# Attention with the value products of four heads side by side, eight heads of exponentials held, and the maxima six heads ahead

### What is the reference?

```python
# l0: 16 heads of 16, causal, with a position term from a running sum of sigmoids
# l1: 16 heads of 8, full: first over 512 tokens (l1a), then over two past sets of 256 (l1r)
s = q @ k.T                        # 512 x 512 for each head
p = exp(s - max(s, over keys))
o = (p @ v) / (p @ ones)           # v and ones: 8 or 16 columns, and one more
# l1r does this for each of the two sets alone and adds the two results
```

### What was edited?

- `rows` run six heads ahead (`LEAD = 6`) and not eight. The maxima of two units can be held (`mx`).
- The bursts and the single matmuls that keep the clock are gone from the loop. In all three attentions one such matmul now stands ahead of each of the eight `rows` matmuls of heads 4 and 5, at the end of the lead.
- GpSimd alone negates the maxima and splits them in three parts, in five instructions in a row. One bf16 matmul turns all three parts at once, and ScalarE copies them once (`keep_maxima`). VectorE has no part in it any more.
- PT and VS hold eight heads (four in l1r). `values(m, part)` takes one key tile of four heads (in l1r of two heads and both sets): four matmuls in a row to the four groups of 32 partitions. One part stands in the loop after each head, for the group of heads before; the parts of the last group follow the loop (16 matmuls, in l1r 8).
- `take`, `turn_out` and `norm` come once for each group as before, one group later; those of the last two groups follow the loop.

```diff
+LEAD = 6
-    KEEP, BURST = (0, 0) if name == "l0a" else (1, 8)
-        mx = s.sb("mx", [P, SETS, UNIT, QT])
+        mx = s.sb("mx", [P, 2, SETS, UNIT, QT])
-        PT = s.sb("PT", [P, 2, COLS])
+        PT = s.sb("PT", [P, HELD, COLS])
...
-                        keep_clock(bank, keepers if i % 2 == 0 else 0)
+                        keep_clock(bank, keepers)
...
-                    pe.wait_ge(mx_copied, u + 1)
+                    pe.wait_ge(mx_split, u + 1)
...
+                    pe.matmul(core.ps[0:PARTS * MXR, 7, 0:P], msplit[:].rearrange("p j n -> p (j n)"), core.ident_bf[:], start=True, stop=True).then_inc(turned, 1)
...
+                def values(m, part):
+                    if part == 0:
+                        if m > 0:
+                            pe.wait_ge(taken, m)
+                        pe.wait_ge(staged, U * (m + 1))
+                        pe.wait_ge(weighed, 2 * U * (m + 1))
+                    for j in range(U):
+                        for k in range(SETS):
+                            kt = ROUNDS * k + part
+                            off, q0, qn = places[kt]
+                            r = 32 * (j * SETS + k)
+                            held = (m * U + j) % HELD
+                            mm = pe.matmul(core.ps[r:r + 32, 6, q0:q0 + qn], VS[:, held, kt, :], PT[:, held, off:off + qn], start=(part == 0), stop=(part == ROUNDS - 1), skip_group_check=True)
...
-                for h in range(2 * UNIT):
+                for h in range(LEAD):
+                    rows(h, keepers=1 if h >= UNIT else 0)
                     if h == UNIT:
                         turn(0, 0)
...
+                for h in range(HEADS):
+                    ahead = h + LEAD
+                    if h % UNIT == 0:
+                        pe.wait_ge(maxima_in, 16 * PARTS * SETS * (h // UNIT + 1))
+                    if ahead < HEADS:
+                        rows(ahead, (0, 1))
+                    weigh(h, 0)
+                    if ahead < HEADS:
+                        rows(ahead, (2, 3))
+                    if ahead % UNIT == 0 and ahead <= HEADS:
+                        turn(turns, outs)
+                        turns += 1
+                    weigh(h, 1)
+                    if h >= U:
+                        values(h // U - 1, h % U)
+                    if h % U == 0 and h >= 2 * U:
+                        turn_out(outs, turns)
+                        outs += 1
+                for part in range(ROUNDS):
+                    values(GROUPS - 1, part)
+                for m in range(outs, GROUPS):
+                    turn_out(m, turns)
...
+                    g.tensor_scalar(mxs[:], flat, -1.0, None, ALU.mult).then_inc(mx_taken, 1)
+                    g.wait_ge(mx_taken, u + 1)
+                    own(g.tensor_copy(msplit[:, 0], mxs[:]))
+                    own(g.tensor_tensor(mrest[:], mxs[:], msplit[:, 0], ALU.subtract))
+                    own(g.tensor_copy(msplit[:, 1], mrest[:]))
+                    g.tensor_tensor(msplit[:, 2], mrest[:], msplit[:, 1], ALU.subtract).then_inc(mx_split, 1)
```

More of the change, by code:

```diff
@@ L556, in weigh, with turn_out @@
                     m.then_inc(scored, 1)
[L558 to L574, removed]
+                places = {}
+                for g, group in enumerate(plan.cols):
+                    for slot, col, kt, q0, qn, _ in group:
+                        places[kt] = (plan.exps[g][2] + (slot - plan.exps[g][0]) * BANK + col, q0, qn)
+                def values(m, part):
[11 more added lines that the diff above has]
+                            mm = pe.matmul(core.ps[r:r + 32, 6, q0:q0 + qn], VS[:, held, kt, :], PT[:, held, off:off + qn], start=(part == 0), stop=(part == ROUNDS - 1), skip_group_check=True)
+                    if part == ROUNDS - 1:
+                        mm.then_inc(valued, 1)
+                def turn_out(m, turns):
                     pe.wait_ge(taken, m + 1)
-                    pe.wait_ge(negated, u)
+                    pe.wait_ge(mx_kept, turns)
                     if m > 0:
@@ L596, in _ @@
                     pe.wait_ge(sets_written, 16 * SETS * PARTS)
-                for u in range(UNITS):
-                    more = u + 1 < UNITS
-                    if more:
-                        turn(u + 1, max(G * u - 1, 0))
-                    pe.wait_ge(row_max, NR * min(UNIT * (u + 2), HEADS))
-                    keep_clock(core.ps[:, row_banks[0], :], BURST)
-                    pe.wait_ge(maxima_in, 16 * PARTS * SETS * (u + 1))
-                    for j in range(UNIT):
-                        h = UNIT * u + j
-                        m = h // U
-                        ahead = h + 2 * UNIT
-                        for k, which in enumerate(((0, 1), (2, 3))):
-                            if ahead < HEADS:
-                                rows(ahead, which[:1] if k else which, KEEP)
-                            weigh(h, k)
-                        if ahead < HEADS:
-                            rows(ahead, (3,))
-                        if h % U == 1 and h > 1:
-                            turn_out(m - 1, u + 2 if more else u + 1)
-                        if h > 0:
-                            values((h - 1) % U, (h - 1) % 2, h - 1, (h - 1) // U)
@@ L618, in _ @@
-                values(U - 1, 1, HEADS - 1, HEADS // U - 1)
-                turn_out(HEADS // U - 1, UNITS)
+                turns, outs = 1, 0
+                for h in range(HEADS):
[16 more added lines that the diff above has]
+                        outs += 1
@@ L659, in _ @@
                 a.activation(warm[:], core.half_neg[0:1, 0:1], ACT.Exp).then_inc(table_in, 1)
[L660 to L661 removed]
+                keep_maxima(0)
                 for h in range(HEADS):
[L663 to L667 removed]
+                    exps(h, 0)
+                    if (h + LEAD) % UNIT == 0 and h + LEAD <= HEADS:
+                        keep_maxima((h + LEAD) // UNIT - 1)
+                    exps(h, 1)
+                    if h % U == U - 1 and h >= U:
                         take(h // U - 1)
[L669 to L671 removed]
+                take(GROUPS - 1)
             @block.gpsimd
             def _(g):
+                own = Chain(g, mx_chain)
                 g.memset(busy[:], 1.0).then_inc(busy_set, 1)
```

131 lines of the change are left out of this document (50 added, 81 removed).

### What did one profiled run look like?

The page is one execution under the profiler, slowest core; times in us unless marked ns, Lnnn a source line. Parts: engine busy times, 40 slices in busy tenths (PEclk is TensorE's granted clock), DMA queues, the critical chain, the costliest instruction groups (busy, mean ns, idle before and its releaser), DMA issues. The chain is left out here.

```text
span 1482.0 us, 18171 instructions; the slowest of 8 cores (1463.3 to 1482.0 us)
## 1 busy us (share of the span) xinstructions
PE 1185.4 (80%) x6128; PEld 622.2 (42%) x6128; DVE 530.4 (36%) x1758; ACT 547.8 (37%) x2266; POOL 197.9 (13%) x596
## 2 busy tenths in 40 slices
PE   3329943189934997649999999999999999998863
PEld 3104421022210222315555566666666666665543
DVE  0425164253004431641111243444444344444434
ACT  0303312023410243303444555555555455553421
POOL 0000041000000000310000011122222122222331
PEclk8657965579965598759999999999999999999996
DMA  9350002300012000000000000000000000000001
GB/s 233 90 68 2 1 8 65 46 1 1 1 29 37 2 2 4 5 15 1 1 1 1 1 1 1 1 1 1 1 1 1 1 1 1 1 1 1 1 1 49
DMA packets 31908, 25.19 MB, mean 17 GB/s; under 512 B 5782, under 2 KB 30377, under 8 KB 31547
## 3 DMA queue, kind: packets, MB, share of 16 engines
q1 hardware_dynamic: 28542, 20.79, 6.3%
q10 hardware_dynamic: 3264, 3.15, 1.7%
HBM read 19.92 MB, written 3.72 MB: 16 GB/s over the span
## 5 line engine op out<-in xcount | busy, mean ns | idle before, releaser
L1801 PE MATMUL ps<-rnn_busy,ident_bf 128*128 128x512 bf16 x1470 | 408.2, 380 | 0.0
L2005 ACT ACTIVATE rnn_act<-ps 64x1 f32<-64x1 f32 x1024 | 167.5, 164 | 299.8 <-PE ps L1911 283.5
L2231 DVE SCALAR_TENSOR_TENSOR rnn_history<-rnn_act,tail_sign 128x1 f32<-128x1 f32 x512 | 112.5, 220 | 433.6 <-ACT rnn_act L2007 433.5
L1912 PE MATMUL ps<-rnn_history,rnn_wh 128*128 128x1 f32 x1024 | 195.8, 261 | 0.0
L1911 PEld LDWEIGHTS ps<-rnn_history,rnn_wh 128*64 128x64 f32 x1024 | 97.8, 134 | 202.4 <-DVE rnn_history L2231 175.1
L1801 PEld LDWEIGHTS ps<-rnn_busy,ident_bf 128*128 128x128 bf16 x1470 | 154.1, 120 | 66.1 <-issue 4.6
L1912 PEld LDWEIGHTS ps<-rnn_history,rnn_wh 128*128 128x128 f32 x1024 | 152.2, 188 | 7.6
L1911 PE MATMUL ps<-rnn_history,rnn_wh 128*64 128x1 f32 x1024 | 141.4, 207 | 0.9 <-DVE rnn_history L2231 0.9
L2007 ACT ACTIVATE rnn_act<-ps 128x1 f32<-128x1 f32 x512 | 87.7, 171 | 12.3
L715 DVE TENSOR_REDUCE l1a_mx<-ps 128x1 f32<-128x512 f32 x64 | 41.7, 687 | 64.8 <-PE ps L533 63.6
L533 PE MATMUL ps<-l1r_KS,l1r_QS 48*128 48x512 bf16 x64 | 32.5, 538 | 38.1 <-DMA l1r_QS<-scratch_rqk 35.1
(11 more groups left out here) (495 smaller groups left out, 1514.9 us busy)
## 6 DMA issues: line engine op xcount, KB each, us to landing
ex_w_in<-in_L_ffn_w_in SPq DMA_DIRECT2D x4, 512.0 KB, 6.4
ex_w_out<-in_moe_w_outT SPq DMA_DIRECT2D x4, 512.0 KB, 8.2
tail_w_in<-in_L_attn_W_in SPq DMA_DIRECT2D x1, 1552.0 KB, 10.5
scratch_qk<-l0p_parts SPq DMA_DIRECT2D x3, 512.0 KB, 2.9
l0a_KS<-scratch_qk ACTq DMA_DIRECT2D x6, 256.0 KB
l0a_QS<-scratch_qk SPq DMA_DIRECT2D x6, 256.0 KB
w_routed<-in_moe_wT SPq DMA_DIRECT2D x1, 1024.0 KB, 8.2
moe_w_gu<-in_moe_gate_upT SPq DMA_DIRECT2D x1, 1024.0 KB
```

The source lines that it names most:

```text
L1801: pe.matmul(idle_ps, core.ident_bf[:], busy[:], start=True, stop=True)
L1912: pe.matmul(ff[:, k:k + 1], wh[:, 0, :], history[:, k:k + 1], start=False, stop=True, skip_group_check=True).then_inc(summed, 1)
L2005: a.activation(act[hf * RNN_H:(hf + 1) * RNN_H, k % 2, 1:2], gates[:, k:k + 1], ACT.Tanh).then_inc(bent_s, 1)
L2231: v.scalar_tensor_tensor(out=history[:, k + 1:k + 2], in0=act[:, k % 2, 1:2], scalar=w.sign[:], in1=act[:, k % 2, 0:1], op0=ALU.add, op1=A ...
```

### How fast was the old version?

| what | us |
|---|---|
| median of 3 runs (lowest, highest) | 1480.03 (1476.24, 1481.38) |
| the profiled execution's own time | 1483.85 |
| its span on the slowest core, core 7 | 1482.0 |
| the spans of the eight cores | 1463.3 to 1482.0 |
| TensorE busy on core 7 | 1185.4 (80%) |
| ScalarE, VectorE, GpSimd busy | 547.8, 530.4, 197.9 |
| the three attentions on core 7, first matmul to last division | 97.5 to 184.0, 287.7 to 418.4, 462.9 to 579.6 |

### What was expected?

TensorE was taken to bound the loops and VectorE's reductions the leads. Savings of 16 (l0a), 55 (l1a) and 36.6 us (l1r) took core 7 from 1482.0 to 1374.4; with allowances for a late core and unseen steps, 1381, range 1354 to 1418.

### Faster or slower?

The kernel now needs 4.4% less time.

The changed kernel takes 1414.76 us (median, 1413.07 to 1415.24) against 1480.70 us of the kernel before in the same runs (1476.24 to 1483.74): a ratio of 0.9555, 95% interval 0.9529 to 0.9581. It is faster, by 66 us; the forecast was 1381, a gain of 99. A third of the expected gain is missing. The time is inside the stated range (1354 to 1418) and outside the main case's own (1366 to 1394): the range holds it because it also took in the nearer half of the rival with the low clock.

A forecast was written before the change was run, and what follows sets the result against it.

The forecast's parts named there:

- main case: The forecast for the whole kernel: 1381 us, own range 1366 to 1394, chance 0.55.
- the rival with the low clock: Clock stays at 1.2 GHz for most of the loops: 1438 us if throughout, 1395 to 1438 partly; chance 0.18.
- the size of the parts: Values on four groups side by side: 1.07 us a head in l1a and l1r, where 3.65 and 1.95 stood.
- the GpSimd chain: In the hand-off of maxima, GpSimd's five dependent instructions end 1.5 us after the last maximum.
- The clock in l1a and l1r: Clock low in the leads, then rising some 5 us into each loop, which starts without gaps.
- the second rival: Clock at 1.2 GHz for most of the loops: 1438 us throughout, 1395 to 1438 partly; chance 0.18.
- two-groups rival: Values run only two groups at a time: 0.85 us more a part, 34 us in all, 1414; chance 0.07.
- The clock in l0a: Clock rises only after head 4 of the loop, when values fill the gap; four heads at 3.44 us before.
- The hand-off stalls: Waits in the loops for the maxima's hand-off: 2 us in l0a, 2.8 in l1a, 3 in l1r.
- The rival of longer waits: Hand-off waits longer by 2 us at each of nine places in the loops: 1399 us; chance 0.07.
- no overlap: Values parts gain nothing in the new order, a part is 3.42 us: 1475 to 1482, no change; chance 0.03.
- slower: Kernel slower than before through GpSimd's five instructions, each needing 2.5 us instead of 0.31; chance 0.02.

The follow-up runs named there:

- e4: Changed kernel with each part of values being one head's four key tiles in turn (in l1r one head's two sets), not four heads side by side: 1444.44 us.
- e1: Changed kernel with one burst of nine 128-row clock-keeping matmuls ahead of the loop in l1a and l1r: 1411.47 us.
- e2: Changed kernel with zero rows added in l1a and l1r, so rows matmuls have 96 rows and weigh matmuls 99 to 102: 1371.92 us.
- e5: Changed kernel with 96-row rows and 99- to 102-row weigh matmuls in l1a and l1r, and no clock-keeping matmuls in the leads: 1371.05 us.
- e6: Changed kernel, narrow rows kept, with nine keepers ahead of the l1a and l1r loops and one ahead of each weigh group there: 1411.25 us.
- e3: Changed kernel without the eight clock-keeping matmuls at the end of each lead: 1408.40 us.
- e8: Changed kernel with zero-padded wide rows in l1a and l1r, no lead keepers, and maxima eight heads ahead instead of six: 1371.04 us.

### Why was the prediction right, and where it was wrong?

**Direction and the size of the parts: right.** The loops were bound by TensorE, the values were the piece that shrank, from 3.55 to 1.00 us a head in l1a, and e4 shows that undoing it brings the old size back (3.55 again). Heads came out at 3.52 for 3.47 and 5.38 for 5.36, the GpSimd chain at 1.55 for 1.5.

**The clock in l1a and l1r: the step that failed**, the one the prediction called its weakest: "I let the clock rise some 5 us into it". On core 1 it stayed at 1.2 GHz through nearly all of l1a's loop (0.53), and in l1r it rose late and was lost again (0.69). The reason given for the rise, that the loop starts without gaps, was true of the gaps (e1: 37.50 of 37.50 us busy) and didn't bring the rise. The evidence against the low clock, that l0a's loop rose with no keepers, didn't carry over: l0a's matmuls have 99 to 102 rows, those of l1a and l1r 48 to 54. The prediction had named a loop at 0.5 as what would show it wrong, and l1a's loop is one. The terms against core 1:

| stage | forecast | measured, core 1 | e2, core 3 |
|---|---|---|---|
| l0a | 70.4 | 63.5 | (unchanged) |
| l1a | 75.6 | 100.5 | 71.7 |
| l1r | 80.1 | 97.0 | 82.2 |
| sum | 226.1 | 261.0 | |

34.9 us too many in the sum; the span is 38.5 above the 1374.4 that the sum gave, nearly all of the rest being the later start. That the time is off by less, 1414.8 - 1381 = 33.8, comes mostly from the 6.6 us between 1374.4 and 1381, which the forecast had added for a late core and for steps it didn't see. With the clock up in e2, the two stages of l1 come to 153.9 for 155.7 forecast, with nothing but the rows changed; the clock rose some 3 us ahead of l1a's loop there, not 5 behind its start. e5, where it rose 5.4 us into the loop, has 72.4 and 78.3 (270.2 to 342.6 and 388.7 to 467.0), with the eight keepers of each lead gone, some 3 us a lead. So the late rise was the term that was mis-sized, by 24.9 + 16.9 us, and the partial form of the second rival (1395 to 1438) is what happened. Its price for l1a, 30 us shorter than before if the clock stays low, is met: 130.7 to 100.5. That the two-groups rival had 1414 as its time is chance: a part at 2.4 GHz took 0.99 us and not 1.7. Two of the small sums are off without effect: 8 x 0.21 + 1.07 is 2.75 and not 2.78, and 97.5 + 4 x 2.6 + 2 x 3.55 is 115.0 and not 114.8.

What held the clock before was the long values and the keepers together. e4 shows that the long values alone bring it up, 20.5 us into l1a's loop, and hold it; e6 that a burst and two keepers a head hold it in l1r on every core and in l1a on one; e1 that the burst alone doesn't. That the number of rows is what makes the difference is shown by e2 against the changed kernel and by e5 against e3, with the same matmuls at the same distances and only zeros added. It is a difference of degree: the narrow loops came to 2.4 GHz too, but late, on some cores only at the end, and mostly right behind 128-row work.

**The clock in l0a: wrong to the other side.** It was to rise after head 4 of the loop; it rose in the lead, with the eight keepers among 99-row matmuls. The stage came out 6.9 us shorter than forecast, but little of that is the keepers' work: without them (e3, core 1) it is 64.3, 6.1 under the forecast, with the clock rising 11 us into the loop (at 129.1). The forecast had put 22 us of the loop at the lower clock (4 x 3.44 + 4.9 + 3.6). So the rise came early with and without the keepers; how much of the 6.1 that explains is not worked out.

**The hand-off stalls** were forecast at 2, 2.8 and 3 us. TensorE's waits for the transfers of the maxima were these, on core 0 in l0a and l1r:

```profile
PE ps L534 <- DMA l0a_QS<-l0a_mparts: 2.9, 3, 1.2
PE ps L552 <- DMA l0a_QS<-l0a_mparts: 1.2, 1, 1.2
...
PE ps L552 <- DMA l1r_QS<-l1r_mparts: 1.8, 1, 1.8
PE ps L534 <- DMA l1r_QS<-l1r_mparts: 1.2, 1, 1.2
```

4.1 in l0a, 3.0 in l1r, and in l1a's loop none on cores 1 and 5, since the heads were slow enough to hide them. With the clock up one such wait in l1a is 0.3 (e5, core 7), for 2.8 forecast, and l1r has 5.2 (2.9 + 2.3, under e8). The rival of longer waits, 18 us more in all, is refuted, and by e8 the stalls are no hidden reserve.

**The other rivals.** "Two groups at a time" and "no overlap" fell with the 0.99 of a part, and "slower" with the 1.38 us of the five GpSimd instructions. What stays open: why identical programs gain, keep or lose the clock at different places on different cores (the changed kernel and e6); the runs vary what a head is made of, not the moment at which it starts.

### What carries over to other kernels?

When a change takes out or shortens work, ask which work held TensorE's clock: here the long f32 values and the keepers did, and the faster loop ran for tens of microseconds at half speed while it was busy without a gap. Matmuls with few contraction rows (the dimension that is summed over, on the partitions) can be padded with zero rows at no cost per matmul (3.53 against 3.52 us a head); here the heads then lifted and for the most part held the clock themselves (0.95 and 0.96 in the loops of l1a and l1r on core 7 of e5), which was worth 43 us and needed no keeper. And compare the granted clock of the same loop over all cores: the spans lay 25 to 30 us apart in the changed kernel and 9 to 10 with wide rows (e5), and a spread that grows is a sign that the time hangs on the clock.

### What was not expected of the hardware?

- TensorE at 1.2 GHz with 37.50 of 37.50 us busy (48- and 51-row matmuls of 512 columns, and value matmuls on four groups), and at 2.4 GHz after 5.40 of 5.40 us of matmuls with 96 and 99 rows.
- A burst of nine 128-row matmuls lifted the clock, and with narrow ones behind it was gone again at once (e1, up at 286.2, down at 289.6).
- Passes on four groups of 32 partitions at once lost nothing, where 0.79 a tile had been the other estimate: a part of eight passes took 1.00 us, and eight on a single group 3.55.
- The same instructions on eight cores had the clock up at different places: in l1a's loop from 328.7 on core 3 and from 366.4 on core 1, and the stage took 87 to 100.5 us.
